# Extra full-row products, moved context products and split first copies in the self-attention statistics of a quantised transformer kernel

**Trace summary.** One profiled execution on the slowest core, in us unless ns is written; L12 is line 12 of the kernel. 1 busy time (PEld: TensorE's weight loads), 2 busy tenths in 40 slices (PEclk: granted clock), 3 DMA queues, 4 the chain that ended last, 5 costly groups with the idle time before them and its releaser, 6 DMA issues. The chain is left out here.

```text
span 942.4 us, 15006 instructions; the slowest of 8 cores (919.2 to 942.4 us)
## 1 busy us (share of the span) xinstructions
PE 805.8 (86%) x5400; PEld 456.8 (48%) x5400; DVE 500.9 (53%) x978; ACT 440.5 (47%) x945; POOL 195.8 (21%) x392
## 2 busy tenths in 40 slices
PE   4998889999887799988688777989988899689875
PEld 3555432333323344444444434666756566457653
DVE  3667475888606776786577734125334413441621
ACT  0221246888846666773056673104725310580450
POOL 1003264566204000100366520010010001001000
PEclk9999955999957789999789996999999999688997
DMA  8300000000000000000500000220024223200000
GB/s 235 72 1 1 0 1 2 1 2 2 2 1 1 1 1 1 1 2 0 211 35 1 2 1 16 95 74 16 1 74 172 78 71 93 64 1 1 1 1 14
DMA packets 10135, 31.76 MB, mean 34 GB/s; under 512 B 2768, under 2 KB 6384, under 8 KB 9296
## 3 DMA queue, kind: packets, MB, share of 16 engines
q1 hardware_dynamic: 9776, 29.34, 9.6%
q10 hardware_dynamic: 288, 1.48, 0.6%
HBM read 30.48 MB, written 0.33 MB: 33 GB/s over the span
## 5 line engine op out<-in xcount | busy, mean ns | idle before, releaser
L1685 DVE TENSOR_REDUCE max_all<-units 128x4 f32<-128x1024 f32 (+1 forms) x120 | 143.5, 1200 | 40.7 <-PE units L1527 20.2
L1657 ACT ACTIVATE l0s_statistics_E<-units,scalars 128x512 f32<-128x512 f32 x160 | 105.4, 688 | 33.9 <-PE units L1552 32.8
L1972 ACT ACTIVATE l0s_apply_E<-units,scalars 128x1024 f32<-128x1024 f32 x80 | 87.4, 1117 | 30.0 <-PE units L1866 30.0
L1552 PE MATMUL units<-l0s_statistics_shifted,arena 32*128 32x256 bf16 x320 | 66.8, 307 | 10.0 <-ACT l0s_statistics_E L1657 9.9
L2054 DVE TENSOR_SCALAR l0s_apply_E_int<-l0s_apply_E 128x1024 bf16<-128x1024 f32 x80 | 54.9, 687 | 30.5 <-ACT l0s_apply_E L1972 30.4
L1657 ACT ACTIVATE l0c_statistics_E<-units,scalars 120x512 f32<-120x512 f32 x80 | 50.7, 684 | 24.8 <-PE units L1549 24.8
L1565 PE MATMUL units<-l0s_statistics_E,l0s_statistics_ones 128*32 128x256 f32 x640 | 61.5, 464 | 0.8 <-ACT l0s_statistics_E L1657 0.8
L1177 PE MATMUL units<-l0s_wqkv_sb,project_turned 128*128 128x320 f32 x192 | 58.9, 451 | 1.5 <-DVE project_turned L1024 1.5
L167 PE MATMUL units<-ident_sb 128*128 128x128 f32 x212 | 31.4, 310 | 19.9 <-DMA ident_sb<-in_ident 11.2
L1177 PEld LDWEIGHTS units<-l0s_wqkv_sb,project_turned 128*128 128x128 f32 x192 | 35.5, 195 | 20.8 <-issue 9.7
L1894 PE MATMUL units<-l0s_apply_E_int,l0s_apply_V 128*32 128x256 bf16 x320 | 34.8, 302 | 12.5 <-DVE l0s_apply_E_int L2054 8.9
(11 more groups left out here) (383 smaller groups left out, 1593.2 us busy)
## 6 DMA issues: line engine op xcount, KB each, us to landing
arena<-in_l0f_w SPq DMA_DIRECT2D x1, 3840.0 KB, 13.2
weights<-in_l1f_w SPq DMA_DIRECT2D x1, 3840.0 KB, 13.2
x_sb<-in_x SPq DMA_DIRECT2D x1, 1920.0 KB, 18.3
arena<-in_l0f_w SPq DMA_DIRECT2D x1, 1600.0 KB, 16.3
weights<-in_l1f_w SPq DMA_DIRECT2D x1, 1600.0 KB, 16.3
arena<-in_l_wo SPq DMA_DIRECT2D x1, 1600.0 KB, 7.4
l0s_wqkv_sb<-in_l0s_wqkv ACTq DMA_DIRECT2D x1, 1440.0 KB, 9.7
weights<-in_l1s_wo SPq DMA_DIRECT2D x1, 800.0 KB, 5.2
```

The lines of the kernel that those rows point to most:

```text
L1552: return nc.tensor.matmul(exp_bank(i * U + u)[0:key_parts, n * N:(n + 1) * N], k_of(i, j, r, k * 128, k * 128 + key_parts), shifted[r:r + ...
L1657: nc.scalar.activation(E[0:key_parts, m % E_UNITS, 0:cols], exp_bank(m)[0:key_parts, 0:cols], ACT.Exp, scale=S[0:key_parts, SCORE:SCORE + ...
L1685: nc.vector.tensor_reduce(G.max_all[:, i * HALVES:(i + 1) * HALVES, AT_ONCE * p:AT_ONCE * (p + 1)] .rearrange("p t h -> p h t"), scores_of ...
L1972: nc.scalar.activation(E[0:kk, n % BUFFERS], unit(n)[0:kk, :, 0:KT * N], ACT.Exp, scale=S[0:kk, SCORE:SCORE + 1]).then_inc(exp_ready.sem, 1)
```

**Timings so far.**

| | us |
|---|---|
| kernel before, median of 3 runs | 934.76 (929.62 to 937.26) |
| profiled execution, its own time | 944.23 |
| profiled execution, span of its slowest core (core 5) | 942.4 |

**Computes.**

```python
def fq_sym(x, bits=8):
    qmax = 2.0 ** (bits - 1) - 1.0
    delta = jnp.maximum(jnp.max(jnp.abs(x)), 1e-08) / qmax
    q = jnp.clip(jnp.round(x / delta), -qmax - 1.0, qmax) * delta
    return x + jax.lax.stop_gradient(q - x)

def attention(x, ctx, Wq, Wk, Wv, Wo, bo, heads):      # heads = 20, dh = 16
    q, k, v = fq_sym(x @ Wq), fq_sym(ctx @ Wk), fq_sym(ctx @ Wv)
    ...
    scores = jnp.einsum('bhnd,bhmd->bhnm', q, k) * dh ** (-0.5)
    w = jax.nn.softmax(scores, axis=-1)
    w = fq_zero(w)                                     # scale from the maximum over all of w
    out = jnp.einsum('bhnm,bhmd->bhnd', w, v)
    ...
h = attention(layer_norm(x, ...), layer_norm(x, ...), Wq1, Wk1, Wv1, Wo1, bo1, heads)   # self
x = x + h
h = attention(layer_norm(x, ...), ctx, Wq2, Wk2, Wv2, Wo2, bo2, heads)                  # cross: "context"
```

**Modification.** Products of the identity with itself that nobody reads are added on TensorE: 4 between the two halves of the shared maximum at the end of the projections and 6 after it, 3 in each of steps 5 to 9 of the self statistics, and 2 in each step of its drain. The five context products of steps 1, 3, 83, 85 and 87 go into steps 0 to 4. The first turned k and q of batch 0 are made in the order k, q, k, q, and the q ones are copied out of PSUM by ScalarE instead of VectorE.

```diff
+    def warm_bank(self, pe, bank, products):
+        for _ in range(products):
+            pe.matmul(self.G.psum[:, bank * 512:bank * 512 + 128], self.G.ident[:, :], self.G.ident[:, :],
+                      start=True, stop=True)
...
                 shared.tensor_turn(pe, S[:, AMAX:AMAX + 3])
                 pe.wait_ge(made.sem, 3)
+                pe.wait_ge(*copied.at(B - 1, len(PROJECTED)))
+                P.warm_bank(pe, 4, WARM_FOUND)
                 shared.tensor_share(pe)
+                P.warm_bank(pe, 4, WARM_SHARED)
...
+WARM_FOUND, WARM_SHARED, WARM_FILL, WARM_DRAIN = 4, 6, 3, 2
+FILL_STEPS = (5, 10)
...
-        first_chunks = k_chunks + q_chunks
+        first_chunks = [c for pair in itertools.zip_longest(k_chunks, q_chunks) for c in pair if c]
...
-            for n, c in zip((1, 3, 83, 85, 87), range(EARLY_CONTEXT + START_CONTEXT, 2 * B - LATE_CONTEXT)):
+            for n, c in zip((0, 1, 2, 3, 4), range(EARLY_CONTEXT + START_CONTEXT, 2 * B - LATE_CONTEXT)):
                 turns.setdefault(n, []).append((c // 2, "ctx", (c % 2,)))
...
                     for i, kind, js in turns.get(n, []):
                         turn_chunk(i, kind, js)
+                    if own_kv and FILL_STEPS[0] <= n < FILL_STEPS[1]:
+                        P.keep_warm(pe, WARM_FILL)
+                    if own_kv and STEPS <= n <= last_step:
+                        pe.wait_ge(max_ready, STEPS)
+                        P.warm_bank(pe, 0, WARM_DRAIN)
...
             @block.scalar
+                for c, (kind, js) in enumerate(first_chunks):
+                    if kind == "q":
+                        act.wait_ge(first_filled, c + 1)
+                        copy_chunk(start_bank(c), 0, kind, js, copy).then_inc(first_read[kind], 1)
...
             @block.vector
                 for c, (kind, js) in enumerate(first_chunks):
-                    v.wait_ge(first_filled, c + 1)
-                    copy_chunk(start_bank(c), 0, kind, js, nc.vector.tensor_copy).then_inc(first_read, 1)
+                    if kind == "k":
+                        v.wait_ge(first_filled, c + 1)
+                        copy_chunk(start_bank(c), 0, kind, js, nc.vector.tensor_copy).then_inc(first_read[kind], 1)
```

More of the change, by code:

```diff
@@ L1 @@
 from contextlib import ExitStack
+import itertools
 import numpy as np
@@ L1348, in statistics_phase @@
             if i >= 1:
-                for p, chunk in zip(turn_places, first_chunks):
+                for p, chunk in zip(turn_places, k_chunks + q_chunks):
                     turns.setdefault((i - 1) * SPAN + p, []).append((i,) + chunk)
@@ L1366, in statistics_phase @@
             P.event(n, 1).sem for n in ("k_scaled", "q_scaled", "q_cleared", "k_int", "q_int"))
-        first_filled, first_read = P.event("first_filled", 0).sem, P.event("first_read", 0).sem
+        first_filled = P.event("first_filled", 0).sem
+        first_read = {kind: P.event(f"first_{kind}_read", 0).sem for kind in "kq"}
         turn_filled, turn_read = P.event("turn_filled", 0).sem, P.event("turn_read", 0).sem
@@ L1493, in turn_chunk @@
                     else:
-                        pe.wait_ge(first_read, len(first_chunks))
+                        pe.wait_ge(first_read["k"], len(k_chunks))
+                        pe.wait_ge(first_read["q"], len(q_chunks))
                     if kind == "ctx":
@@ L1514, in wait_scores @@
                         if i == 0:
-                            chunk = next(c for c, (k2, js) in enumerate(first_chunks) if k2 == kind and tile in js)
-                            pe.wait_ge(first_read, chunk + 1)
+                            chunks = k_chunks if kind == "k" else q_chunks
+                            pe.wait_ge(first_read[kind], next(c for c, (_, js) in enumerate(chunks) if tile in js) + 1)
                         else:
```

**Forecast.** TensorE and its clock were taken to bound the self statistics. Ending them at about 257 us, plus 665 us for the slowest core's rest, less 2 us for a full-clock start, gave 920.0 us, range 910 to 931.

**After the run.** New time over old: 0.9955, so close to no change.

| | before | after |
|---|---|---|
| median of 20 runs, us | 936.16 | 932.58 |
| profiled execution: its own time, us | 944.23 | 932.08 |
| profiled execution: slowest core, us | 942.4 | 930.3 |
| profiled execution: median of the 8 cores, us | 928.7 | 924.6 |

The ratio of after to before is 0.9955 (95% interval 0.9934 to 0.9976): 0.45% less, 4 us, clear of noise but within 1%, where about 15 us were forecast; 932.58 us lies outside the stated range.

A forecast was written before the change was run, and what follows sets the result against it.

The forecast's parts named there:

- TensorE's clock bounds the self statistics, and the fill's thin work lets it fall: Self statistics: TensorE's clock sets the pace, falling near 120 us behind the fill; steps take 2.36 us at 0.50, 1.62 at 1.00.
- The clock then stays up on all cores, and the stage ends at 257 us: Self statistics: denser full-row work keeps the clock at 1.00; their end moves from 270 us (core 5: 281.5) to about 257.
- the 663 us of the sum: Everything behind the self statistics on the slowest core: 665 us, less 2 us for a next phase starting at full clock.
- The moved context products save 4 to 7 us in the drain and cost 2 us in the fill: Self statistics: the drain loses three context products, over 7 us on core 5, about 4 elsewhere; the fill pays 2 us.
- the clock's recovery: Steady steps of the self statistics return to full clock: 15 us gained on core 5, 6 to 9 us on others.
- The rest takes 654 to 665 us as before, less 2 us for a next phase that starts at full clock: All stages behind the self statistics: cores need 654 to 665 us more, the slowest decides, and the next phase saves 2 us.
- The strongest way to the other side, added products at the low clock, 944 us: Self statistics and barrier: clock falls anyway, added products cost 19 us, less 10 for moved contexts; 944 us; slower: chance 0.04.

**Why the prediction was wrong.**

The main cause of the measured outcome: the change holds TensorE's clock at 1.00 through the self statistics, which take 155.7 us instead of 165.2 us on the typical core, and of these 9.5 us more than half is lost again behind them (the typical core, the median of eight, ends only 4.1 us earlier), most of it in the last two blocks, 3.6 us, whose code is the same. On each core the clock changes only at evenly spaced moments, and these blocks now start at a costlier place between two of them. And on two of eight cores the clock still falls to 0.50 in the fill, the first steps of the stage, which the slowest core pays. The median of 20 runs moved from 936.16 to 932.58 us.

- **TensorE's clock bounds the self statistics, and the fill's thin work lets it fall.** Right. Steps took 2.36 us each at 0.50 and 1.62 us at 1.00 before; after, 23 steps took 35.4 us, 1.54 us each. With the unread products taken out and the rest of the change left, the stage took 165.5 us or more and the clock fell again in three places. By the Trainium skill, page "TensorE: Matmul & The Clock Gate", section "What's actually happening", the low clock is the default and activity releases it. The traces of the kernel before agree: on its slowest core TensorE was busy 3.12 of 5 us at the barrier and 3.96 of 5 us in the fill, and each time the clock then fell to 0.50.
- **The clock then stays up on all cores, and the stage ends at 257 us.** This step failed, and it is the first that did. Six cores ended their sums at 257.2 to 260.0 us, but two at 265.1 and 266.6 us, and the slowest core was one of these. Their clock fell to 0.50 for 17.1 and 13.7 us just behind a gap of 0.98 us in which TensorE waits for the first copies. With 4 products more in that gap all eight cores took 155.7 us, and in two kernels with these products no core of 16 fell behind it, against 5 of 16 in two kernels without them. The forecast treated a fill with fewer gaps as a fill without. This is what the forecast missed by: on the slowest core the sums ended at 266.6 us instead of 257 us, 9.6 us late; behind them it took 663.7 us, 0.7 us more than the 663 us of the sum; and the time of an execution is 1.8 us longer than the span of its slowest core (932.08 and 930.3 us), which the sum left out. The three make 12.1 us, 932.08 us against 920 us. A slowest core with a lower clock is the rule (0.916 to 0.925 in 17 of 20 executions, where undisturbed cores had 0.930 or more), though the stage in which it fell is known for the profiled execution only. The gap is not the only place of a fall: with 7 products added in the feed-forward of block 2 instead, the clock of one core fell 24.8 us into the self statistics.
- **The moved context products save 4 to 7 us in the drain and cost 2 us in the fill.** Mis-sized. With them moved back and the unread products kept the stage took 156.2 us (157.1 us on two cores) instead of 155.7 us. The forecast took their price at the low clock, 2.49 us each, and counted it beside the clock's recovery, which had already halved it; and each of the first five steps grew to 1.86 us (start of a product to start of the next, 115.76 to 117.62 us) from about 1.15 us (six reductions in 6.88 us before), 0.7 us for each product.
- **The rest takes 654 to 665 us as before, less 2 us for a next phase that starts at full clock.** The upper bound held, 662 to 665 us on every core (span less the end of the sums); the 2 us did not come, and the next phase, the self-attention's apply, took 174.1 us instead of 171.9 us on the typical core. But before, the eight cores were spread over 654 to 665 us, and afterwards seven of eight took 663.7 us or more: the typical core lost 5 us. In the last two blocks alone it went from 149.3 to 152.9 us, with 47.8 us at 0.50 instead of 39.3 us. One microsecond more work ahead of these blocks brought them to 142.8 us with 20.5 us at 0.50 on seven of eight cores. Part of the move comes from the change itself, in a stage the forecast left out: the copies are split in the cross statistics too, whose first scores start 0.80 us earlier there; with only that undone, the last two blocks took 145.6 to 150.2 us. Without the unread products, where the self statistics were as long as before, they still took 153 us.
- **The strongest way to the other side, added products at the low clock, 944 us.** It did not happen: the clock did not stay low on any core. Products are cheap here, 1.11 us for four, where TensorE would wait.

With both losses taken away (4 products in the gap, 7 ahead of the last two blocks) and nothing else changed, the slowest core of the profiled execution ended at 918.1 us and the execution took 919.93 us, the 920 us that were forecast. That execution needed a shift that the change does not have, and 10 us less in the last two blocks that the forecast did not count; that its time equals the forecast one is luck.

What stays open: why a start at one place costs 20.5 us at 0.50 and another 47.8 us. The places were read and one was tried, not derived, and the place is not all: two cores that started these blocks within 0.02 us of each other took 142.9 and 152.1 us, and in the kernel before, starts at 1.4 us gave 144.6 to 148.8 us. The apply stage of the self-attention shows the same dependence. In two executions of the kernel before, the cores that began it 2.7 to 2.9 us behind a moment of the clock took 174.1 to 174.3 us (six cores), and those that began it at 0.4 to 0.8 us took 171.7 to 171.9 us (seven cores); with the change six of eight began it at 2.6 to 2.9 us and took 174.1 to 174.3 us. So 2.2 us of the gain went there, by the place at which the shorter stage ends, which other executions may draw otherwise.

**What to carry to other kernels.**

When TensorE's clock moves between two levels, read each stage's duration and low time on every core, before and after: a stage that you did not touch can give back what you won, and the slowest core is the one with the worst draw of all stages. Unread full-row products are worth trying in every gap of a thin stretch, the short one behind the first copies included: here a stretch with a gap of 1 us led to 17.1 us at 0.50 and cost one core 6.8 us (162.5 us instead of 155.7 us), and 4 products of 1.11 us in all kept it away. A helper shared by two stages changes both; look for the second before you forecast.

**What the runs showed of the hardware.**

- The recorded changes of TensorE's granted clock between 1.00 and 0.50 lie on evenly spaced moments on each core (29 changes of core 0 after, within 0.001 us). The same 632 matmuls of the last two blocks took 111.0 us of TensorE time where the blocks started 0.4 us behind such a moment, 112.9 us at 1.3 us, 119.4 us at 3.0 us and 122.1 us at 2.8 us.
- The clock between these two levels is granted by core: in one execution of the changed kernel six cores had no low stretch in the self statistics and two had 17.1 and 13.7 us.
- A third level showed on some cores of the experiments' chips: 0.81 through the projections, which took 118.3 us and more there instead of 107 us. One such core of the kernel without unread products:

```profile
30.00:110.00 80.00, 78.93 (x277) 44.62 (x276) 43.36 (x81) 14.51 (x27) 11.49 (x6) 0.81 0.01 3
```

  The Trainium skill, page "TensorE: Matmul & The Clock Gate", section "Seeing it yourself", names a peak-current limit at 13/16 of the clock, 81.2%, that takes a whole die. The level agrees; here it also showed on two cores of a die while the other two had 1.00 (two at 118.3 and 118.8 us, two at 107.7 and 108.7 us), and the runs decide.
